# Constants and masks built on chip, small operands fetched later, and the first projection reordered, at the front of a Mamba-2 and MoE layer

**Profile.** The page is one execution under the profiler, slowest core; times in us unless marked ns, Lnnn a source line. Parts: engine busy times, 40 slices in busy tenths (PEclk is TensorE's granted clock), DMA queues, the critical chain, the costliest instruction groups (busy, mean ns, idle before and its releaser), DMA issues.

```text
span 174.1 us, 2929 instructions; the slowest of 8 cores (172.5 to 174.1 us)
## 1 busy us (share of the span) xinstructions
PE 166.6 (96%) x1031; PEld 146.7 (84%) x1031; DVE 105.9 (61%) x238; ACT 94.9 (55%) x178; POOL 85.2 (49%) x82
## 2 busy tenths in 40 slices
PE   5999999999999999999999999999999999999990
PEld 4587887888999899988888888888888888889980
DVE  0636996867667579564776654444444555546584
ACT  3467999988833553675446544444444444443341
POOL 8243999986935400274464444444444444440022
PEclk9999999999999999999999999999999999999997
DMA  3990160002422320038945898865555687120003
GB/s 110 186 260 14 25 250 0 2 2 59 128 62 88 104 80 0 4 128 163 294 149 154 195 136 182 159 224 160 164 155 145 151 150 171 66 60 4 2 0 121
DMA packets 11215, 19.61 MB, mean 113 GB/s; under 512 B 1840, under 2 KB 4784, under 8 KB 11200
## 3 DMA queue, kind: packets, MB, share of 16 engines
q1 hardware_dynamic: 10768, 19.27, 43.0%
q10 hardware_dynamic: 432, 0.15, 0.4%
HBM read 18.86 MB, written 0.56 MB: 112 GB/s over the span
## 4 chain that ended last, share of the span: by engine, by line
PE 88%; DVE 3%; DMA 2%; POOL 2%; issue 2%; ACT 1%; POOLq 0%; DVEq 0%; ACTq 0%
PE bank L1163 16%; PE bank L1164 16%; PE bank L1165 16%; PE bank L1498 6%; PE bank L1499 6%; PE bank L1500 6%; PE bank L1363 4%; DMA x_in<-in_x 2%; PE bank L1323 2%; PE bank L1308 1%; PE bank L1301 1%; PE bank L1207 1%; PE bank L1172 1%; POOL win_lo L442 1%; PE bank L1346 1%
## 5 line engine op out<-in xcount | busy, mean ns | idle before, releaser
L442 POOL TENSOR_TENSOR w_lo<-win_raw,w_hi 128x768 fp32r<-128x768 f32 x15 | 27.8, 1853 | 34.7 <-ACT w_hi L612 33.4
L705 ACT ACTIVATE seg_hi<-bank 128x512 fp32r<-128x512 f32 (+2 forms) x36 | 18.1, 503 | 48.3 <-DVE bank L1069 48.3
L442 POOL TENSOR_TENSOR win_lo<-win_raw,win_hi 128x768 fp32r<-128x768 f32 (+1 forms) x12 | 21.7, 1805 | 23.3 <-ACT win_hi L612 22.6
L1082 DVE TENSOR_TENSOR seg_lo<-bank,seg_hi 128x512 fp32r<-128x512 f32 (+1 forms) x34 | 19.8, 581 | 17.2 <-ACT seg_hi L705 16.9
L1066 DVE TENSOR_TENSOR weighted<-bank,spread 128x512 f32<-128x512 f32 (+1 forms) x24 | 15.5, 647 | 22.0 <-ACT bank L695 21.3
L1163 PE MATMUL bank<-xt_hi,win_hi 128*128 128x512 f32 (+1 forms) x78 | 27.9, 357 | 0.1
L1164 PE MATMUL bank<-xt_lo,win_hi 128*128 128x512 f32 (+1 forms) x78 | 27.5, 353 | 0.0
L1165 PE MATMUL bank<-xt_hi,win_lo 128*128 128x512 f32 (+1 forms) x78 | 27.5, 353 | 0.0
L1163 PE MATMUL bank<-xt_hi,w_hi 128*128 128x512 f32 (+1 forms) x72 | 25.7, 357 | 0.0
L1164 PE MATMUL bank<-xt_lo,w_hi 128*128 128x512 f32 (+1 forms) x72 | 25.2, 350 | 0.0
L1165 PE MATMUL bank<-xt_hi,w_lo 128*128 128x512 f32 (+1 forms) x72 | 25.2, 349 | 0.0
(11 more groups left out here) (225 smaller groups left out, 358.8 us busy)
## 6 DMA issues: line engine op xcount, KB each, us to landing
win_raw<-in_moe SPq DMA_DIRECT2D x27, 384.0 KB, 3.8
spread<-comb_scratch SPq DMA_DIRECT2D x7, 256.0 KB, 5.1
spread<-comb_scratch SPq DMA_DIRECT2D x4, 224.0 KB, 4.0
spread<-comb_scratch SPq DMA_DIRECT2D x4, 192.0 KB, 4.6
spread<-comb_scratch SPq DMA_DIRECT2D x4, 160.0 KB, 4.4
x_in<-in_x SPq DMA_DIRECT2D x2, 256.0 KB, 4.8
win_raw<-in_W_in SPq DMA_DIRECT2D x2, 256.0 KB, 7.0
win_raw<-in_W_in SPq DMA_DIRECT2D x1, 512.0 KB, 9.1
```

Source lines behind the costliest of these rows:

```text
L442: nc.gpsimd.tensor_tensor(w_lo[slot_of(c)][:, w_cols(c)], raw[c % RAW_SLOTS][:, w_cols(c)], f32(w_hi[slot_of(c)][:, w_cols(c)]), ALU.subtr ...
L705: nc.scalar.activation(h_hi[h_slot(s)][rows, cols], hidden_bank(s)[rows, cols], ACT.Copy).then_inc(sem("h_hi_done"), 1)
L1082: nc.vector.tensor_tensor(dst, hidden_bank(s)[rows, cols], f32(h_hi[h_slot(s)][rows, cols]), ALU.subtract).then_inc(sem("h_lo_done"), 1)
```

**Starting point.**

| what | value |
|---|---|
| time, median of 3 runs | 175.75 us (175.25 to 176.0) |
| time of the profiled execution | 175.86 us |
| its span, slowest core (core 0) | 174.1 us |
| spans of the other cores | 172.5 (cores 1 and 5) to 173.3 us |
| TensorE busy | 166.6 us (96%) |
| VectorE, ScalarE, GpSimd busy | 105.9, 94.9, 85.2 us |
| share of TensorE in the chain that ended last | 88% |

**Reference program.**

```python
x = L0_attn_u                                  # (8, 512, 256), one sequence to a core
x = x + _layernorm(_L0_attn_ref(_layernorm(x, axis=-1), ...), axis=-1)
x = x + _layernorm(_L0_ffn_ref(_layernorm(x, axis=-1), ...), axis=-1)
# in _L0_attn_ref (a Mamba-2 block)
zxbcdt = u @ W_in                              # (256, 1156)
z, xBC, dt = jnp.split(zxbcdt, [D_INNER, D_INNER + CONV_DIM], axis=-1)
dt = jax.nn.softplus(dt + dt_bias)
xBC = jax.nn.silu(causal_dwconv(xBC, conv_w, conv_b))
...
A = -jnp.exp(A_log)
y, _final = ssd(x_scaled, A_dt, B, C, CHUNK)   # decays from masked running sums of A * dt
...
return y @ W_out
```

**Change tried.** The constant of ones that the warm-up multiplies is set by VectorE instead of GpSimd, and the warm-up multiplies it by itself. It waits for that constant alone, and has one more matmul at the first reciprocal root. GpSimd builds the identity and both masks with selections on an index; their three fetches are gone, with the copy of `later`. ScalarE issues the fetch of the small operands behind the scaling of x's first half, and takes the exponent of A_log behind the third weight part. GpSimd, not ScalarE, makes the high part of the first weight part. GpSimd builds the first decay mask before it scales the output weight. TensorE turns x's second half before the products with the low part of the first weights.

```diff
 X_PARTS, Z_PART = (1, 2), 3
-WARM_UP, MORE, FILL = 8, 2, 3
+WARM_UP, MORE, AT_ROOT, FILL = 8, 2, 1, 3
...
         causal = alloc("causal", [P, P])
-        later = alloc("later", [P, P])
         later_r = alloc("later_r", [P, P], F32R)
...
                     sp.dma_start(win_raw[:, :, cols], w_in_v[:, :, cols]).then_inc(sem(f"win_loaded{i}"), 16)
-                sp.dma_start(causal[:], causal_d).then_inc(sem("causal_loaded"), 16)
                 sp.dma_start(w_o[:], w_out.rearrange("(h p) n -> p h n", p=P)).then_inc(sem("wo_loaded"), 16)
...
             def _(pool):
-                nc.gpsimd.memset(f32(seg_hi[:, 0, :]), 1.0)
                 for i in range(2):
...
                 pool.wait_ge(sem("constants_set"), 1)
+                pool.wait_ge(sem("first_set"), 1)
+                all_ones = f32(seg_hi[:, 0, 0:P])
+                nc.gpsimd.affine_select(ident[:], all_ones, [[-1, P]], ALU.is_equal, 0.0, base=0, channel_multiplier=1).then_inc(sem("ident_set"), 1)
+                nc.gpsimd.affine_select(causal[:], all_ones, [[1, P]], ALU.is_ge, 0.0, base=0, channel_multiplier=-1).then_inc(sem("causal_set"), 1)
+                nc.gpsimd.affine_select(later_r[:], all_ones, [[-1, P]], ALU.is_ge, 0.0, base=-1, channel_multiplier=1).then_inc(sem("later_r_done"), 1)
                 nc.gpsimd.memset(c_act[:], 0.0)
...
+                def high_win_first():
+                    cols = W_IN_PARTS[0]
+                    pool.wait_ge(sem("win_loaded0"), 16)
+                    nc.gpsimd.tensor_copy(win_hi[:, :, cols], win_raw[:, :, cols]).then_inc(sem("win_hi_first"), 1)
                 def split_win(i):
                     cols = W_IN_PARTS[i]
-                    pool.wait_ge(sem("win_hi_done"), i + 1)
+                    if i == 0:
+                        pool.wait_ge(sem("win_hi_first"), 1)
+                    else:
+                        pool.wait_ge(sem("win_hi_done"), i)
                     nc.gpsimd.tensor_tensor(win_lo[:, :, cols], win_raw[:, :, cols], f32(win_hi[:, :, cols]), ALU.subtract).then_inc(sem("win_lo_done"), 1)
...
+                high_win_first()
                 for i in range(len(W_IN_PARTS)):
...
-                pool.wait_ge(sem("later_loaded"), 16)
-                nc.gpsimd.tensor_copy(later_r[:], later[:]).then_inc(sem("later_r_done"), 1)
                 pool.wait_ge(sem("rw_loaded"), 16)
...
                         pool.wait_ge(sem("a_lo_done"), 1)
-                        pool.wait_ge(sem("causal_loaded"), 16)
-                        pool.wait_ge(sem("warm"), 3)
+                        pool.wait_ge(sem("causal_set"), 1)
+                        pool.wait_ge(sem("warm"), 4)
                     for dst, part in ((seg_hi, a_hi), (seg_lo, a_lo)):
...
+                masks(0)
                 scale_w_o()
-                for q in range(QS):
+                for q in range(1, QS):
                     masks(q)
...
             def _(act):
-                act.dma_start(small[:], small_d).then_inc(sem("small_loaded"), 16)
-                act.dma_start(ident[:], ident_d).then_inc(sem("ident_loaded"), 16)
                 nc.scalar.preload_act_table_set("natural_log_exp_and_others")
-                act.wait_ge(sem("small_loaded"), 16)
-                nc.scalar.activation(aneg[:], alog_row, ACT.Exp).then_inc(sem("a_exp_done"), 1)
-                act.wait_ge(sem("a_exp_done"), 1)
-                nc.scalar.activation(aneg[:], aneg[:], ACT.Copy, scale=-1.0).then_inc(sem("dt_step"), 1)
...
                 scale_x_odd(0)
-                high_win(0)
+                act.dma_start(small[:], small_d).then_inc(sem("small_loaded"), 16)
                 high_x(0)
...
                 high_x(1)
-                act.dma_start(later[:], later_d).then_inc(sem("later_loaded"), 16)
                 high_win(2)
+                act.wait_ge(sem("small_loaded"), 16)
+                nc.scalar.activation(aneg[:], alog_row, ACT.Exp).then_inc(sem("a_exp_done"), 1)
+                act.wait_ge(sem("a_exp_done"), 1)
+                nc.scalar.activation(aneg[:], aneg[:], ACT.Copy, scale=-1.0).then_inc(sem("dt_step"), 1)
...
             def _(dve):
+                nc.vector.memset(f32(seg_hi[:, 0, :]), 1.0).then_inc(sem("first_set"), 1)
...
-                dve.wait_ge(sem("causal_loaded"), 16)
+                dve.wait_ge(sem("causal_set"), 1)
                 dve.wait_ge(sem("cb_filled"), 1)
...
                     for i in range(n):
-                        last = nc.tensor.matmul(bank[7][:], rows_r[0][:], seg_hi[:, 0, :], start=True, stop=True)
+                        last = nc.tensor.matmul(bank[7][:], seg_hi[:, 0, 0:P], seg_hi[:, 0, :], start=True, stop=True)
                     last.then_inc(sem("warm"), 1)
-                pe.wait_ge(sem("constants_set"), 1)
+                pe.wait_ge(sem("first_set"), 1)
                 keep_warm(WARM_UP)
...
                 keep_warm(MORE)
-                pe.wait_ge(sem("ident_loaded"), 16)
+                pe.wait_ge(sem("rs0_done"), 1)
+                keep_warm(AT_ROOT)
+                pe.wait_ge(sem("ident_set"), 1)
                 turn_input(0)
...
-                pe.wait_ge(sem("win_hi_done"), 1)
+                pe.wait_ge(sem("win_hi_first"), 1)
                 pe.wait_ge(sem("xt_hi_done"), 1)
                 project_bc(0, win_hi, xt_hi, True, False)
+                turn_input(1)
                 pe.wait_ge(sem("win_lo_done"), 1)
                 project_bc(0, win_lo, xt_hi, False, False)
-                turn_input(1)
                 pe.wait_ge(sem("xt_lo_done"), 1)
```

**Outcome.** The edit cost 1.1% of the run time.

The changed kernel takes 177.35 us (median of 6 runs, 177.18 to 178.61) against 175.5 us before (median, lowest 175.0). The ratio is 1.0113, with a 95% interval of 1.0083 to 1.0144: slower by 1.1%, where a gain of 0.5% was forecast.

A forecast was written before the change was run, and what follows sets the result against it. The prediction took one chain, from x's landing to the B and C projection, as the bound, not an engine. Its terms summed to 0.6 to 1.2 us gained, giving 174.8 us, range 174.0 to 175.8.

The forecast's parts named there:

- off that path: Outside the bounding chain: earlier warm-up, masks built on GpSimd, exponent of A_log behind the third weight part, order of decay masks.
- the sum: Total gain forecast from the changes on the chain into the first large projection: 0.6 to 1.2 us, some lost.
- The path into TensorE's first projection: Chain from x's first half through statistics, reciprocal root, transposes and copy to the B and C projection; gain 0.6 to 1.2 us.
- the order of the transposes: Transposes of x's second half go ahead of two low-weight matmuls; copy and high projection move up by 0.4 us.
- the high weights on GpSimd: High part of the weights made on GpSimd: gain of 0 to 0.4 us where the first weight part lands late.
- x sooner by 0.2 to 0.4 us: With less small-queue traffic (identity, small operands, late mask) beside x's transfer, x should land 0.2 to 0.4 us sooner.
- A time won at the front passes to the end nearly whole: Core 1 starts its first large projection 1.54 us sooner and its span is 1.6 us shorter, so front gains pass through.
- The rival: Warm-up ends about 0.9 us earlier, matmuls stay slow longer; with late identity 176.8 us; chance of over 0.5% slower 0.09.

**Why the prediction was wrong.**

**The main cause.** The kernel became 1.1% slower because the small operands are fetched behind x, the input weight and the output weight. Asked for at 5.6 us, with about 1.6 MB of other transfers still to run (what the queues moved from then on), the 20.5 KB land near 12.9 us, and the exponent of A_log and the first convolution start stand in ScalarE's list until they are there. TensorE then lacks dt for 0.6 to 1.7 us. With that one fetch put back to ScalarE's first instruction and all the rest of the change left in, the kernel took 175.26 us, a ratio of 0.9993 (0.9968 to 1.0018) instead of 1.0113. With the late fetch alone, in the kernel before, it took 177.85 us (1.0137), but that run supports only a part of this: the wait for dt made 0.75 us of its 2.35 us in the mean of the cores, and the rest is a collision of VectorE and GpSimd that the changed kernel does not have.

**The loss is in two parts.** The idle time itself and the clock that fell after it. With five matmuls put into the gap the clock stayed at 1.00 and the ratio was 1.0049, so the clock cost about 1.1 us (in the profiled run, cores whose clock fell lost 1.2 us on the others in the stretch behind the gap). The rest, from 1.0049 to 0.9993, is 0.56% or 1.0 us, and it is the wait.

**The step that failed: what was counted as "off that path".** The prediction set the exponent of A_log behind the third weight part aside as harmless, at a cost of nothing, and it saw the small fetch only as traffic taken out of x's way. In place of nothing the runs showed about 2.1 us (from 0.9993 to 1.0113), more than the 0.6 to 1.2 us that the sum held as gain. It never asked when a fetch issued that late would land. The trace before had the answer close by: the input weight's last part took 9.1 us to land and the output weight 9.6 us, and first convolution starts came at 11.5 to 13.4 us, so a fetch issued at about 6 us had 5.5 to 7.4 us to land, while the transfer engines of core 0 were still 87% busy from 12 to 13 us. It also had a late fetch on the same queue: the 64 KB of the mask `later`, issued at 9.6 to 11.5 us, when less was left ahead of it, took 2.9 to 4.6 us. What had looked like slack was measured against a fetch at 0.73 us with an empty queue (3.5 us).

**The path into TensorE's first projection was right in kind.** The forecast was that everything up to it would gain 0.6 to 1.2 us. The start of the first large projection moved from 12.22 to 11.61 us in the mean of the cores, and the latest core from 13.48 to 12.01 us. So the gain was there at 11.6 us and lost 3 us later. Its parts (the order of the transposes, the high weights on GpSimd) were not tried apart, and one part the sum did not hold: on core 0, the slowest one before, the four transposes of x's second half took 1.05 us, and in the changed kernel they took 0.60 to 0.66 us on every core.

**x sooner by 0.2 to 0.4 us: not shown.** x's first half was taken up at 4.14 us in the mean before, 4.00 us after, and 4.28 us with the small operands first and no identity fetch. The cores of one run lie between 3.6 and 5.1 us, so a term of this size doesn't stand out.

**A time won at the front passes to the end nearly whole: borne out where nothing new stands behind the front.** With the output weight's fetch held back, so that the small operands came in time, the second projection started 0.81 us sooner than before and the kernel took 174.68 us, 0.9955 (0.9933 to 0.9977) of the time before, or 0.8 us. That this is near the forecast of 174.8 us does not bear the forecast out, since this kernel holds a second change. With the small operands simply first, the second projection started 0.44 us sooner and the gain in time couldn't be told from zero (0.9968 to 1.0018).

**The rival had the right sign by another road.** It was that the warm-up, ending sooner, would leave TensorE at the slow pace of its filler for longer, to 176.8 us. The filler was not slower: three of its matmuls took 0.94 to 1.08 us on all eight cores, where they had taken 1.63 us on core 0 and 1.36 us on core 1 before. The identity was ready at 1.9 us. The clock did fall, but at about 16 us, from the gap at the dt transposes.

**What to carry to other kernels.**

- Before a small fetch is moved back to make room for a large one, add up what is already queued when it is issued and what its first user needs. A small transfer is not quick when a megabyte stands ahead of it: here 20.5 KB took 7.3 us instead of 2.2.
- A wait stands in the way of everything behind it in that engine's list. The wait for the fetch stood at an operation of 0.2 us, but the copy that TensorE wanted stood behind it.
- Price an idle gap of TensorE with the clock that may follow it. Here a gap of 1.5 to 1.7 us drew another 1.1 us behind it, and five matmuls whose result nobody reads took this second part away. To take the wait away was worth about as much again.

**What the runs showed of the hardware that was not expected.**

**A small transfer on its own queue did not overtake.** The small operands go through ScalarE's queue (q10) and all large transfers through SyncE's (q1). On core 1 of the changed kernel, the queues from 5.5 to 9 us and from 9 to 11 us (packets, MB, share of 16 engines) were:

```profile
q1 hardware_dynamic: 760, 0.83, 93.9%
```

```profile
q1 hardware_dynamic: 469, 0.56, 93.2%
q10 hardware_dynamic: 103, 0.02, 5.8%
```

For 3.4 us after the issue not one of its packets ran (and on none of the eight cores one before 9 us), then 103 of 144 in 2 us, and two as late as 12.5 to 13 us. The Trainium skill, page "DMA: Bandwidth & Descriptors", section "Queues, rings and completion order", says that each engine takes turns between the queues it has work for. The second stretch fits that; the first doesn't, and the measurement decides. Why the packets started so late was not tried. Less ahead of them made them land sooner (5.5 us with 538 KB less).

**One collision of VectorE and GpSimd costs a whole operation.** With the fetch late in the kernel before, a VectorE product of 128x16 took 1.86 us instead of 0.17, until GpSimd's product, begun 0.07 us earlier, had ended; that one took its 1.9 us as before. TensorE lost 1.6 us by it in that kernel. The Trainium skill, page "SBUF — State Buffer", section "Who interferes with whom", states that a VectorE product of two inputs in SBUF contends with what GpSimd reads. The trace agrees: both inputs of that product lie in SBUF, while the convolution taps, with one input in PSUM, kept their length beside the same GpSimd operation in the kernel before (nine in 6.03 us, and 5.99 us for nine in the run where GpSimd did this product earlier).

**Equal gaps did not always bring the clock down.** In the profiled run of the changed kernel waits of 1.5 to 1.7 us did and one of 1.4 us did not. In that of the kernel before with the late fetch alone, core 1 waited 1.7 us, and its matmuls kept their 0.23 us. What else decides it stays open.
